# Moving the block scales and the x normalisation of an FP4 feed-forward to other engines

## What was changed

The product with the scales goes from VectorE to GpSimd, into one of eight buffers instead of six, and the rounded values get a second buffer, the block statistics four. The x pieces are normalised on ScalarE, as x times rstd plus (minus mean times rstd); GpSimd computes that bias. VectorE's order is one step deeper: in the step of piece n it scales n, sums and rounds n - 1, finishes the reciprocal of n + 1, and writes source and maxima of n + 2. The x pieces stand behind slices 0 and 2 instead of 1 and 2. TensorE's transposes and ScalarE's copies run four slices behind instead of three. `front_scaled` is called `scaled`; what is cut below are new buffer numbers and the declarations of two semaphores.

```diff
-LT = 3
+LT = 4
...
-            if k in (1, 2) and t + 1 < NT:
-                pieces.append(("x", t + 1, k - 1))
+            if k in (0, 2) and t + 1 < NT:
+                pieces.append(("x", t + 1, k // 2))
...
-    NQ = 6
+    NQ = 8
...
-    tv, qv = sb("t", [128, 512], F32), sb("q", [128, 512], BF16)
-    bm = [sb(f"bm{i}", [128, 96], F32) for i in range(2)]
+    tv, qv = sb("t", [128, 512], F32), [sb(f"q{i}", [128, 512], BF16) for i in range(2)]
+    bm = [sb(f"bm{i}", [128, 96], F32) for i in range(4)]
...
     def gpsimd_f1(g):
-        g.memset(mh[:], -0.5).then_inc(mh_set, 1)
-        g.wait_ge(mh_set, 1)
-        for t in range(NT):
+        def rstd_mean(t):
             c = (t % 2) * 16
             g.wait_ge(var, t + 1)
             g.tensor_tensor(lst[:, c + 15:c + 16], lst[:, c + 14:c + 15], mh[:], ALU.pow).then_inc(rstd, 1)
+            g.wait_ge(rstd, t + 1)
+            g.tensor_scalar(lst[:, c + 14:c + 15], lst[:, c + 12:c + 13], lst[:, c + 15:c + 16], -1.0,
+                            ALU.mult, ALU.mult).then_inc(nmr, 1)
+
+        def out(n):
+            w = width(pieces[n])
+            g.wait_ge(nq, n + 1)
+            if n >= NQ:
+                g.wait_ge(tr, group[pieces[n - NQ]] + 1)
+            g.tensor_tensor(qb[n % NQ][:, 0:w].rearrange("p (b i) -> p b i", i=16),
+                            qv[n % 2][:, 0:w].rearrange("p (b i) -> p b i", i=16),
+                            bm[n % 4][:, 32:32 + w // 16].unsqueeze(2).broadcast_to([128, w // 16, 16]),
+                            ALU.mult).then_inc(qs, 1)
+
+        g.memset(mh[:], -0.5).then_inc(mh_set, 1)
+        g.wait_ge(mh_set, 1)
+        rstd_mean(0)
+        out(0)
+        out(1)
+        rstd_mean(1)
+        for n in range(2, len(pieces)):
+            if n + 2 < len(pieces):
+                what, t, k = pieces[n + 2]
+                if what == "h" and k == 0 and t + 1 < NT:
+                    rstd_mean(t + 1)
+            out(n)
 
     def vector_f1(v):
         def stats(t):
             c = (t % 2) * 16
             v.wait_ge(x_in[t % 3], 16 * (t // 3 + 1))
             if t >= 2:
-                v.wait_ge(sw, at[("x", t - 2, 1)] + 1)
+                v.wait_ge(xs, 2 * t - 2)
             for i in range(2):
                 v.bn_stats(lst[:, c + 6 * i:c + 6 * i + 6], xt[t % 3][:, i * 512:(i + 1) * 512]).then_inc(bn, 1)
             v.wait_ge(bn, 2 * t + 2)
         def front_source(n):
             what, t, k = pieces[n]
             w = width(pieces[n])
-            if n >= 2:
-                v.wait_ge(ys, n - 1)
-            if what == "x":
-                c = (t % 2) * 16
-                v.wait_ge(rstd, t + 1)
-                v.tensor_scalar(src[n % 2][:], xt[t % 3][:, k * 512:(k + 1) * 512], lst[:, c + 12:c + 13],
-                                lst[:, c + 15:c + 16], ALU.subtract, ALU.mult).then_inc(sw, 1)
-            else:
+            if what == "h":
                 m = NK * t + k
+                if n >= 2:
+                    v.wait_ge(ys, n - 1)
                 v.wait_ge(um, m + 1)
                 v.wait_ge(sil, m + 1)
                 v.tensor_tensor(src[n % 2][:, 0:w], pu[m % 2][:, 0:w], sg[m % 2][:, 0:w], ALU.mult).then_inc(sw, 1)
 
         def front_max(n):
+            what, t, k = pieces[n]
             w = width(pieces[n])
-            v.wait_ge(sw, n + 1)
-            if n >= 2:
-                v.wait_ge(qs, n - 1)
-            v.tensor_reduce(bm[n % 2][:, 0:w // 16].unsqueeze(2), src[n % 2][:, 0:w].rearrange("p (b i) -> p b i", i=16),
+            if what == "h":
+                v.wait_ge(sw, NK * t + k + 1)
+            else:
+                v.wait_ge(xs, 2 * t + k + 1)
+            if n >= 4:
+                v.wait_ge(qs, n - 3)
+            v.tensor_reduce(bm[n % 4][:, 0:w // 16].unsqueeze(2), src[n % 2][:, 0:w].rearrange("p (b i) -> p b i", i=16),
                             AX.X, ALU.max, apply_absolute_value=True).then_inc(rd, 1)
 
...
+        def scaled(n):
...
         def back_round(n):
             w = width(pieces[n])
             v.wait_ge(ts, n + 1)
-            if n >= 1:
-                v.wait_ge(qs, n)
-            v.scalar_tensor_tensor(out=qv[:, 0:w], in0=av[n % 2][:, 0:w], scalar=1.5 * ROUND, in1=tv[:, 0:w],
+            if n >= 2:
+                v.wait_ge(qs, n - 1)
+            v.scalar_tensor_tensor(out=qv[n % 2][:, 0:w], in0=av[n % 2][:, 0:w], scalar=1.5 * ROUND, in1=tv[:, 0:w],
                                    op0=ALU.max, op1=ALU.subtract).then_inc(nq, 1)
 
-        def back_out(n):
-            w = width(pieces[n])
-            v.wait_ge(nq, n + 1)
-            if n >= NQ:
-                v.wait_ge(tr, group[pieces[n - NQ]] + 1)
-            v.tensor_tensor(qb[n % NQ][:, 0:w].rearrange("p (b i) -> p b i", i=16),
-                            qv[:, 0:w].rearrange("p (b i) -> p b i", i=16),
-                            bm[n % 2][:, 32:32 + w // 16].unsqueeze(2).broadcast_to([128, w // 16, 16]),
-                            ALU.mult).then_inc(qs, 1)
-
+        N = len(pieces)
         stats(0)
-        for n in range(len(pieces) + 1):
-            last = n == len(pieces)
-            if n == 2:
-                back_sum(1)
-                back_round(1)
-                back_out(1)
-            if not last:
-                front_source(n)
-            if n and n != 2:
+        front_max(0)
+        front_max(1)
+        for step in (front_scale, front_recip, scaled):
+            step(0)
+            step(1)
+        for n in range(2):
+            back_sum(n)
+            back_round(n)
+        stats(1)
+        front_source(2)
+        front_max(2)
+        front_scale(2)
+        front_recip(2)
+        front_source(3)
+        front_max(3)
+        for n in range(2, N + 1):
+            if n < N:
+                scaled(n)
+            if n > 2:
                 back_sum(n - 1)
-            if not last:
-                front_max(n)
-            if n and n != 2:
+            if n + 1 < N:
+                front_scale(n + 1)
+            if n > 2:
                 back_round(n - 1)
-            if not last:
-                front_scale(n)
-            if n and n != 2:
-                back_out(n - 1)
-            if last:
-                break
-            front_recip(n)
-            what, t, k = pieces[n]
-            if what == "h" and k == 0 and t + 1 < NT:
-                stats(t + 1)
-            if what == "h" and k == LT and t:
-                add(t - 1)
-            front_scaled(n)
+            if n + 1 < N:
+                front_recip(n + 1)
+            if n + 2 < N:
+                what, t, k = pieces[n + 2]
+                if what == "h" and k == 0 and t + 1 < NT:
+                    stats(t + 1)
+                if what == "h" and k == LT + 1 and t:
+                    add(t - 1)
+                front_source(n + 2)
+                front_max(n + 2)
         add(NT - 1)
 
...
+        def silu(m):
+            t, k = m // NK, m % NK
+            w = ISL[k][1] - ISL[k][0]
+            s.wait_ge(gm, m + 1)
+            if m >= 2:
+                s.wait_ge(sw, m - 1)
+            s.activation(out=sg[m % 2][:, 0:w], in_=pg[m % 2][:, 0:w], func=AF.Silu).then_inc(sil, 1)
+
+        def x_source(n):
+            what, t, k = pieces[n]
+            c = (t % 2) * 16
+            if n >= 2:
+                s.wait_ge(ys, n - 1)
+            s.wait_ge(nmr, t + 1)
+            s.activation(out=src[n % 2][:], in_=xt[t % 3][:, k * 512:(k + 1) * 512], func=AF.Identity,
+                         scale=lst[:, c + 15:c + 16], bias=lst[:, c + 14:c + 15]).then_inc(xs, 1)
 
...
-        for n, (what, t, k) in enumerate(pieces):
-            m = NK * t + k
-            w = width(pieces[n])
-            if what == "h":
-                s.wait_ge(gm, m + 1)
-                if m >= 2:
-                    s.wait_ge(sw, at[("h", (m - 2) // NK, (m - 2) % NK)] + 1)
-                s.activation(out=sg[m % 2][:, 0:w], in_=pg[m % 2][:, 0:w], func=AF.Silu).then_inc(sil, 1)
-            if n and n != 2:
-                magnitude(n - 1)
-            if what == "h":
-                if m >= LT:
-                    copy_h(m - LT)
-                if k in (4, 5) and t + 1 < NT:
-                    copy_x(t + 1, k - 4)
-            elif n == 1:
-                magnitude(1)
-                copy_x(0, 0)
-                copy_x(0, 1)
-        magnitude(len(pieces) - 1)
+        x_source(0)
+        x_source(1)
+        magnitude(0)
+        magnitude(1)
+        copy_x(0, 0)
+        copy_x(0, 1)
+        silu(0)
+        x_source(3)
+        for n in range(2, len(pieces)):
+            magnitude(n)
+            if n + 2 < len(pieces):
+                what, t, k = pieces[n + 2]
+                if what == "x":
+                    x_source(n + 2)
+                else:
+                    m = NK * t + k
+                    silu(m)
+                    if m >= LT:
+                        copy_h(m - LT)
+                    if k in (4, 5) and t + 1 < NT:
```

(12 more changed lines are left out.)

## The program it belongs to

```python
def fp4_quant_dequant(x):                      # blocks of 16 along the last dim
    xb = x.reshape(shape[:-1] + (shape[-1] // 16, 16))
    scale = jnp.maximum(jnp.max(jnp.abs(xb), axis=-1, keepdims=True) / 6.0, 1e-12)
    xn = xb / scale
    idx = jnp.searchsorted(_MID, jnp.abs(xn))
    return (_GRID[idx] * jnp.sign(xn) * scale).reshape(shape)

def fp4_linear(x, w):
    return jnp.einsum('bsk,nk->bsn', fp4_quant_dequant(x), fp4_quant_dequant(w))

x = _layernorm(x)                              # H, I = 1024, 2816
h = silu(fp4_linear(x, w_gate)) * fp4_linear(x, w_up)
out = residual + fp4_linear(h, w_down)
```

## Baseline

| | before |
|---|---|
| time, median of 3 | 2598.32 us (2592.77 to 2620.14) |
| profiled execution: its time; span of its slowest core | 2594.44 us; 2592.9 us |
| spans of the 8 cores | 2583.1 to 2592.9 us |
| busy, share of the span: TensorE, VectorE, ScalarE, GpSimd | 82%, 79%, 58%, 4% |
| from 2200 to 2300 us: TensorE, VectorE, ScalarE, GpSimd busy | 74.89, 84.99, 27.41, 1.95 us |
| the same 100 us: granted TensorE clock | 0.85 of full |

### Its profile

How to read it: one execution, slowest core, us unless ns; L and a number is a source line. 1 busy time by engine, 2 the same in 40 slices (tenths; PEclk the granted TensorE clock), 3 DMA queues, 4 the chain that set the end, 5 groups by cost and what they waited for, 6 DMA issues and landing times. The chain is left out here.

```text
span 2592.9 us, 39915 instructions; the slowest of 8 cores (2583.1 to 2592.9 us)
## 1 busy us (share of the span) xinstructions
PE 2132.6 (82%) x11648; PEld 752.7 (29%) x11648; DVE 2040.6 (79%) x2820; ACT 1496.2 (58%) x1872; POOL 95.0 (4%) x92
## 2 busy tenths in 40 slices
PE   4589999999986699899999999986536878778787
PEld 1232222222221244322222222222113434334343
DVE  4769999999996588589999877735458888888887
ACT  1249999999996344388888888881112222222222
POOL 1000000000000000000000000002210000000000
PEclk9799999999999799999999999998768889888899
DMA  8350011101003622233333332418850000000000
GB/s 175 112 108 22 20 41 41 41 20 21 33 1 63 100 78 69 74 82 107 106 106 98 89 76 68 99 63 192 201 142 9 25 33 17 34 17 34 26 24 25
DMA packets 158351, 174.46 MB, mean 67 GB/s; under 512 B 116256, under 2 KB 120352, under 8 KB 158000
## 3 DMA queue, kind: packets, MB, share of 16 engines
q1 hardware_dynamic: 118816, 148.84, 19.5%
q0 software_dynamic: 39328, 23.08, 6.4%
HBM read 124.58 MB, written 44.70 MB: 65 GB/s over the span
## 5 line engine op out<-in xcount | busy, mean ns | idle before, releaser
L548 DVE TENSOR_TENSOR a_msk<-a_psS,a_emask 128x1024 f32<-128x1024 f32 x512 | 593.7, 1217 | 26.4 <-PE a_psS L708 21.6
L635 ACT ACTIVATE a_ebf<-a_msk 128x1024 bf16<-128x1024 f32 x512 | 532.2, 1053 | 41.3 <-DVE a_msk L548 13.3
L640 ACT ACTIVATE a_ebf<-a_psS 128x1024 bf16<-128x1024 f32 x512 | 505.8, 1027 | 78.6 <-PE a_psS L708 75.6
L707 PE MATMUL a_psS<-a_qb,a_kb 64*128 64x512 bf16 x1024 | 394.2, 385 | 71.9 <-ACT a_ebf L640 41.9
L718 PE MATMUL a_pA<-a_ebf,c_v_all 128*64 128x512 bf16 x1024 | 413.4, 404 | 17.5 <-ACT a_ebf L635 17.1
L719 PE MATMUL a_pA<-a_ebf,c_v_all 128*64 128x512 bf16 x1024 | 414.4, 405 | 0.0
L708 PE MATMUL a_psS<-a_qb,a_kb 64*128 64x512 bf16 x1024 | 397.3, 388 | 0.0
L724 PE MATMUL a_pB<-a_ebf,c_ones 128*64 128x512 bf16 x1024 | 391.4, 382 | 0.0
L723 PE MATMUL a_pB<-a_ebf,c_ones 128*64 128x512 bf16 x1024 | 389.8, 381 | 0.8 <-ACT a_lsum L624 0.2
L679 PE MATMUL a_pj<-c_u_fm,c_wqk 128*128 128x512 bf16 x960 | 325.4, 387 | 12.2 <-DVE a_kb L532 5.1
L1329 ACT ACTIVATE f_a<-f_y 128x512 bf16<-128x512 f32 (+1 forms) x128 | 77.1, 602 | 324.3 <-DVE f_y L1260 324.2
(11 more groups left out here) (154 smaller groups left out, 3065.9 us busy)
## 6 DMA issues: line engine op xcount, KB each, us to landing
xs<-r_xt SPq DMA_DIRECT2D x32, 512.0 KB, 3.2
a_emask<-a_gtab SPq DMA_DIRECT2D x16, 992.0 KB, 8.8
p_wch<-f_wg SPq DMA_DIRECT2D x22, 512.0 KB, 4.9
p_wch<-f_wu SPq DMA_DIRECT2D x22, 512.0 KB, 4.8
p_wch<-f_wd SPq DMA_DIRECT2D x32, 352.0 KB, 3.9
r_xt<-x SPq DMA_DIRECT2D x16, 512.0 KB, 4.1
r_xt<-xs SPq DMA_DIRECT2D x16, 512.0 KB, 4.0
f_xt<-xs SPq DMA_DIRECT2D x16, 512.0 KB, 3.3
```

What stands on the lines that cost most here:

```text
L548: v.tensor_tensor(m3, p3, e3, ALU.mult).then_inc(mk, 1)
L635: s.activation(out=ebf[g % NE][:], in_=msk[g % NM][:], func=AF.Exp).then_inc(ex, 1)
L640: s.activation(out=ebf[g % NE][:], in_=psS[g % 2][:], func=AF.Exp, scale=np.float32(0.125)).then_inc(ex, 1)
L707: pe.matmul(psS[g % 2][:, 0:512], k[0:64, ksl], q[0:64, qsl], start=True, stop=True, tile_position=(0, 0))
```

## A guess before measuring

VectorE was taken to set the last FFN's pace, TensorE's 31 us a tile the floor. Some 6.5 us net off 39.24 left 32.5, hand-overs made 33.5; 5.7 us times 16, about 91 us, gave 2507 us, range 2470 to 2560.

## Timing with the edit

Faster: a run takes 3.8% less time than it did.

| | before | changed |
|---|---|---|
| time, median of 4 runs each | 2595.96 us | 2501.96 us (2497.97 to 2507.13) |
| ratio to before, 95% interval | | 0.9622 (0.9586 to 0.9658) |
| profiled execution: its time; span of its slowest core | 2594.44; 2592.9 us | 2507.13; 2505.6 us |

What follows compares the result with a forecast made beforehand.

Steps and rivals of the forecast that it cites:

- The scale product: Last FFN, VectorE: moving the scale multiplication off it takes away 4.7 to 5.1 us a tile, narrow pieces included.
- GpSimd's speed: GpSimd's product with the scales: an estimated 1.2 us for 512 columns, from 2349 ns for 128x1024.
- The feared case: GpSimd product of 2.35 us or more at 512 stalls VectorE's two-SBUF-input products and sums; kernel 2600 us; 1 chance in 10.
- The x normalisation: Last FFN, VectorE: taking x normalisation off it saves about 1.1 us a tile.
- The deeper order: VectorE's wait for ScalarE's magnitude goes, about 2.2 us a tile; source followed at once by its maximum gives back 1.5.
- The tile of before: Last FFN before the change: one tile of 128 rows takes 39.24 us, from one load issue to the next.
- The cost of handing buffers to and fro: VectorE and TensorE nearly balance and still hand over single and double buffers: VectorE's 32.5 us becomes about 33.5 a tile.
- the 31 us put down for it: TensorE's 132 passes and 30 transposes of a tile: an estimated 31 us, the floor the change cannot pass.
- the 32.5 us forecast for VectorE alone: VectorE's time per last-FFN tile after some 6.5 us net are taken off: about 32.5 us, close to TensorE's 31.

## Afterwards

### Why the prediction was right, and which terms were not

The main cause of the measured outcome is that the product with the scales left VectorE, the engine that set the pace, in an order that hides it on GpSimd. From the deeper order alone (0.9891 of before) to the deeper order with the scales on GpSimd (0.9635), a tile of the last FFN fell from 39.31 to 35.09 us. That is 4.22 of the 6.51 us by which the whole change shortens it, from 41.10 to 34.59. The order alone gave 1.79 us (41.10 to 39.31), the product moved alone, in the old order, 1.20, and both together 6.01: about half of that comes only when the two meet. The move of x, put on top, gave 0.50. With the product alone put back on VectorE the changed kernel took 2542.54 us, so some 40 of its 94 us hang on that place. What is called the order here holds also the place of the x pieces, the added buffers and TensorE's transposes four slices behind; no run took these apart.

The mechanism was right: work taken off VectorE, and fewer waits. That the time came out within 5 us is partly luck. The terms were forecast as some 4.9 us for the product, 1.1 for x and 0.7 for the order, and measured as 4.22, 0.50 and 1.79: two were too large and one too small, and the sums, 6.7 and 6.51, agree. The forecast then took nearly 1 us off for hand-overs, which brought it to 5.7; the measured terms hold that cost already.

- **The scale product, forecast as 4.7 to 5.1 us a tile.** Right in the deeper order: between the two kernels that differ in it alone, with x on VectorE, VectorE's busy time falls from 408.61 to 349.46 us in 12 tiles, 4.9 a tile, and 4.22 reached the tile. It was right only there, which the forecast did not say. With the scales moved to GpSimd alone, in the old order, the tile lost 1.20 us and the kernel took 0.9925 of its time. GpSimd's product of 1.06 us then runs beside VectorE's product with the reciprocals at six of the eight pieces, and that one goes from 690 to 968 ns in the mean of the wide pieces: of the 63.3 us that the instructions taken off had, 29.7 are given back on the spot. In the new order the source and the maximum of a later piece stand there instead, and these don't suffer: beside GpSimd's product a maximum took 0.63 us. The Trainium skill, SBUF — State Buffer, section "Who interferes with whom", says that a VectorE instruction with two SBUF inputs contends with a GpSimd instruction that reads SBUF; the traces agree (1.09 us where the two overlap in the old order and 1.04 in the new one, 0.68 where they do not).
- **GpSimd's speed, estimated at 1.2 us for 512 columns.** It was 1.06 us. The feared case, a product of 2.35 us that blocks VectorE at every piece, did not come. (Its price was added up wrongly: 0.85 us on six pieces and 1.6 on two are 8.3 us, which leads from 33.5 us to about 42 and not to the 39 that the forecast gave.) A smaller one did: where an x piece comes in, there is no source on VectorE to fill the time, the overlap remains, and the mean of the product with the reciprocals is 784 ns.
- **The x normalisation, forecast as 1.1 us a tile.** Over-sized, and for the same reason: 0.50 us with the scales on GpSimd, 1.39 with the scales on VectorE. The x source on VectorE costs 1.24 us a tile with the wait behind it, but it also covers GpSimd's product, and without that cover 0.71 us are lost in collisions.
- **The deeper order, forecast as 2.2 us of waiting for ScalarE less 1.5 us given back.** The sign was right; the net of 0.7 us was too small against 1.79. The order alone removed nearly all of VectorE's waits, 5.7 us a tile: also 2.2 us for TensorE's up product and 1.2 behind its own instructions, which the forecast left out. It brought 1.4 us behind the new neighbours (1.5 had been estimated) and 2.9 us for the load of x, which the forecast did not see. The sum into the x buffer now stands only one piece ahead of the statistics of the next tile in that buffer, while its store and load take about 6 us (2210.35 to 2216.34 in the changed kernel).
- **The tile of before, read as 39.24 us.** This was a misreading: load issues are not evenly spaced, since a load waits for a store to land. Stores of results are 41.10 us apart in the mean. The forecast of 33.5 us after was low as well (34.59). What counted was the difference, 5.7 forecast against 6.51, and so 2507 us forecast against 2502 measured. A tile shows 104 us for 16 where the kernel shows 94, because the profiled core has the shortest tile of the eight; by the medians of the cores the difference is 6.18 us.
- **The cost of handing buffers to and fro, put at about 1 us a tile.** It was 2.4 us, and what the forecast left out is TensorE's clock. The second x piece of the next tile was quantised so late that TensorE stood for it (30.4 us in 12 tiles). A fourth x buffer alone changed the name of VectorE's wait, from the load (40.3 us) to TensorE (37.2), and left the tile at 34.16 us: there TensorE waited 2.07 us for the piece, then ran its next sixteen matmuls in 5.3 us instead of 3.6, for most of this at a granted clock of 0.50; the next tile's first up product came late by both, and VectorE waited for it. With that piece also one place earlier the tile fell to 32.15 us and the kernel to 2463.25 us. TensorE's waits fell by only 0.3 us a tile; 1.7 us came from its work, which then ran at the full clock. This work is 30.35 us a tile at the full clock, near the 31 us put down for it, but 32.70 us in the kernel before (granted clock 0.87) and 31.95 in the changed one (0.95). The tile of 32.15 us lies near the 32.5 us forecast for VectorE alone, but by chance, since that figure came from the misread 39.24.

Not tried: the earlier x piece with three buffers, so how much of the last 2.4 us the fourth buffer carries in that order is open.

### What to carry to other kernels

Moving an operation to GpSimd paid here only as far as VectorE had something else to do meanwhile that GpSimd didn't slow (1.20 us a tile in one order, 4.22 in another); look up which instruction follows the hand-over, and price the overlap there, not only the other engine's speed. When an order is made deeper, follow each buffer once round, from its last reader through store and load to its next user, since waits that vanish in one place come back there. A long wait of the pacing engine is not yet the cause: take it away alone, and if the same time turns up under another name, look for the loop that holds both. And compare an engine's time for the same instructions as well as its waits: TensorE's 2040 matmuls took 364 to 396 us in these kernels, and between two of them 20 us of this stood in VectorE's profile as a wait for TensorE.

### What the runs showed of the hardware

GpSimd's product took 1.05 us although a VectorE product with two SBUF inputs began 0.52 us into it; it was VectorE's that stretched from 0.68 to 1.08 us. A block maximum and a product with one input in PSUM took 0.63 us beside it. The other way round was seen with the x normalisation on VectorE, an instruction with one fp32 tensor input: in one such place (it began 0.03 us earlier and took 0.45) GpSimd's product took 1.33 us, and the mean of all 512-wide ones rose from 1056 to 1135 ns. The granted TensorE clock of the stage rose with TensorE's share of work: 0.87 before, 0.95 after, 1.00 with the earlier x piece, while its waits in 12 tiles fell from 100.8 to 30.4 and 21.7 us. With four x buffers alone the clock was 0.50 from 2259.20 to 2262.30 us, behind a wait of 2.07 us, and eight matmuls of 128x512 took 3.38 us; behind a wait of 1.77 us, with the earlier x piece, the clock was 1.00 and they took 1.89. The length of the wait does not decide it alone: behind one of 2.20 us in the changed kernel (from 2210.54) they also took 1.89. An ACTIVATE from SBUF that normalises 512 fp32 columns with a scale and a bias per row took 799 ns, where VectorE took 449 to 540 for the same.
